# The third layer's feed-forward loop run once per token half, with the start of the next attention made beside its second half

**Profiler page.** The page is one execution under the profiler, slowest core; times in us unless marked ns, Lnnn a source line. Parts: engine busy times, 40 slices in busy tenths (PEclk is TensorE's granted clock), DMA queues, the critical chain, the costliest instruction groups (busy, mean ns, idle before and its releaser), DMA issues. The chain is left out here.

```text
span 947.0 us, 15412 instructions
## 1 busy us (share of the span) xinstructions
PE 731.6 (77%) x5675; PEld 486.6 (51%) x5679; DVE 729.3 (77%) x1283; ACT 507.7 (54%) x787; POOL 289.7 (31%) x350
## 2 busy tenths in 40 slices
PE   5976647777776638965769999925988859899997
PEld 4763313333332226744558888821322225788886
DVE  5998669999999967988866654378788684787776
ACT  1495358788778837842544454334555643333332
POOL 2800067666666630001000000016778840000000
PEclk9979855555555559986879999975899988999999
DMA  9358135655556411120000019926200011111101
GB/s 316 120 113 170 39 78 84 106 101 101 101 101 112 87 26 22 34 39 7 1 0 1 1 31 154 86 58 143 53 19 2 3 52 34 51 51 46 39 18 45
DMA packets 150075, 62.67 MB, mean 66 GB/s; under 512 B 118896, under 2 KB 145648, under 8 KB 150000
## 3 DMA queue, kind: packets, MB, share of 16 engines
q1 hardware_dynamic: 148784, 61.39, 31.4%
q10 hardware_dynamic: 1216, 0.30, 0.1%
HBM read 26.67 MB, written 7.41 MB: 36 GB/s over the span
## 5 line engine op out<-in xcount | busy, mean ns | idle before, releaser
L1011 ACT ACTIVATE a_probs_pair<-banks,a_bias,a_qscale 128x1024 uint8<-128x1024 f32 x128 | 154.4, 1208 | 40.6 <-DVE a_bias L1059 34.5
L1055 DVE TENSOR_REDUCE a_top<-banks 128x1 f32<-128x1024 f32 x128 | 155.6, 1216 | 10.1 <-PE banks L910 10.1
L894 POOL CAST a_probsT<-a_probs_pairT 128x1024 bf16<-128x1024 uint8 x128 | 128.5, 1042 | 55.7 <-DMA a_probs_pairT<-a_probs_pair 28.8
L910 PE MATMUL banks<-kT,a_qT 48*128 48x512 bf16 x256 | 77.5, 605 | 56.2 <-ACT a_probs_pair L1011 53.6
L2113 ACT ACTIVATE a_e<-banks 128x1024 f32<-128x1024 f32 x64 | 65.0, 1023 | 48.8 <-PE banks L2046 47.7
L1969 POOL TENSOR_TENSOR w2T<-a_e 128x512 f32<-128x512 f32 x64 | 82.2, 1303 | 25.9 <-ACT a_e L2113 25.8
L2162 DVE TENSOR_REDUCE a_negtop<-banks 128x4 bf16<-128x1024 f32 x64 | 75.5, 1212 | 15.1 <-PE banks L2034 15.0
L910 PEld LDWEIGHTS banks<-kT,a_qT 48*128 48x128 bf16 x256 | 13.3, 101 | 92.1 <-ACT a_probs_pair L1011 83.6
L921 PEld LDWEIGHTS banks<-v,a_probsT 128*128 128x128 bf16 x1024 | 35.5, 105 | 45.2 <-POOL a_probsT L894 22.6
L2407 DVE SCALAR_TENSOR_TENSOR x<-banks,f_comb,x 128x256 f32<-128x256 f32 x128 | 55.6, 477 | 0.2 <-PE banks L2294 0.2
L2263 PE MATMUL banks<-f_xT_high,f_w_high 128*128 128x512 f32 x136 | 53.8, 395 | 0.0
(11 more groups left out here) (312 smaller groups left out, 1891.0 us busy)
## 6 DMA issues: line engine op xcount, KB each, us to landing
f_w_raw<-in_L_ffn_experts_gate_up SPq DMA_DIRECT2D x16, 256.0 KB, 2.7
k_parts_dram<-a_kop SPq DMA_DIRECT2D x4, 768.0 KB, 10.7
a_kop<-k_parts_dram SPq DMA_DIRECT2D x2, 1536.0 KB, 23.3
q_parts_dram<-a_parts SPq DMA_DIRECT2D x32, 96.0 KB, 2.0
w2T<-q_parts_dram SPq DMA_DIRECT2D x16, 192.0 KB, 3.7
w2T<-in_L_ffn_w_gating SPq DMA_DIRECT2D x2, 1024.0 KB, 11.7
f_w_raw<-in_L_ffn_experts_down SPq DMA_DIRECT2D x16, 128.0 KB, 2.7
x<-in_x SPq DMA_DIRECT2D x2, 512.0 KB, 5.3
```

The lines of the kernel that those rows point to most:

```text
L894: nc.gpsimd.tensor_copy(aT[:, k % NV, e_, :, :].rearrange("p c q -> p (c q)"), twoT[:, k % NA, :, :].rearrange("p c q -> p (c q)").bitcast(U8)
L910: mm = nc.tensor.matmul(bank[2 * (u % NS) + c][:, :], qT[rows, j % 2, h, :], m.kT[rows, h, :], start=True, stop=True)
L1011: nc.scalar.activation(two[:, k % NA, :].bitcast(U8).rearrange("p (n two) -> p n two", two=2)[:, :, u % 2], m.two_banks[u % NS][:, :], ACT ...
L1055: nc.vector.tensor_reduce(top[:, at], m.two_banks[u % NS][:, :], X, ALU.max, negate=True).then_inc(s_top, 1)
```

**Starting point.**

| | us |
|---|---|
| median of 3 runs (lowest to highest) | 949.29 (948.76 to 953.27) |
| the profiled execution | 948.79 |
| its span | 947.0 |
| TensorE busy | 731.6 (77%) |
| VectorE busy | 729.3 (77%) |
| ScalarE busy | 507.7 (54%) |
| GpSimd busy | 289.7 (31%) |

**Computes.**

```python
x = x + _L2_xattn_ref(_layernorm(x), ctx, mask)
# ffn2: MLP_DIM = 2048, weights decoded from 4 bits to fp32
x_ = _layernorm(x)
gate = jnp.einsum('th,nh->tn', x_, Wg)
up = jnp.einsum('th,nh->tn', x_, Wu)
x = x + jnp.einsum('tn,hn->th', gelu(gate) * up, Wd)
# attention3: 8 heads over the 64 tokens of a sequence, so 8 x 8 rows of 256
qh = _layernorm(x).reshape(B, 8, 8, 256)     # kh = vh = ctx.reshape(B, 8, 8, 256)
qk = jnp.einsum('bhdq,bhdl->bhql', qh, kh) * 8 ** -0.5
sm = jax.nn.softmax(qk, axis=-1)
x = x + gamma * jnp.einsum('bhql,bhdl->bhdq', sm, vh).reshape(B, 64, 256)
x = x + _L3_ffn_ref(_layernorm(x), ...)
```

**Change tried.**

`ffn2` takes all 16 chunks for half 0 and then all 16 for half 1, so the weights of each chunk are split twice, once for each half. The result of half 0 is complete after the first 16 units. A new class `Attention3Input` holds what the start of `attention3` needs, and `ffn2` works it in beside its second half: the norm of half 0 at units 16 and 17, the split into parts at units 17 to 20, the way through DRAM after the keys have gone theirs, the first eight `top` products at units 22 to 29, and the turning of their maxima at unit 31. `attention3` starts with `top` product 8; the norm of half 1 is taken into its loop, and GpSimd splits the tiles of half 1 after `exp` products 2, 6, 10 and 14.

```diff
+class Attention3Input:
+
+
+    UT = H3
+    KR = NC3 * N3
+
+    def __init__(self, nc, ctx, sems, m):
+        def sb(name, shape, dt=F32):
+            return ctx.enter_context(nc.sbuf_tensor(name, shape, dt))
+
+        self.nc, self.m = nc, m
+        late = m.packed[:, 2, :].bitcast(F32).rearrange("p (j n) -> p j n", n=D)
+        early = m.packed[:, 0:2, :].rearrange("p g n -> p (g n)").bitcast(BF16)
+        self.norms = [Norm(nc, ctx, sems, f"a3_{half}", late[:, half * HT:(half + 1) * HT, :]) for half in range(HALVES)]
+        self.parts = [sb("a3_parts", [P, HT, NC3, D], BF16)]
+        self.neg = sb("a3_negtop", [P, NT * H3, 4], BF16)
+        self.negT = sb("a3_negtopT", [4 * H3, NT, P], BF16)
+        self.first = early.rearrange("p (u n) -> p u n", n=D)
+        self.repeats = [c for c in range(NC3) if Q_PARTS[c] in Q_PARTS[:c]]
+        self.at = [Q_PARTS.index(i) for i in range(3)]
...
+    def split(self, dve, j):
+        nc, xn = self.nc, self.norms[0].xn[:, j, :]
+        dve.wait_ge(self.norms[0].s_xn, j + 1)
+        for n, c in enumerate(self.at[:2]):
+            nc.vector.tensor_copy(self.parts[0][:, j, c, :], xn).then_inc(self.s_parts, 1)
+            dve.wait_ge(self.s_parts, 3 * j + n + 1)
+            nc.vector.tensor_tensor(xn, xn, self.parts[0][:, j, c, :], ALU.subtract).then_inc(self.s_chain, 1)
+            dve.wait_ge(self.s_chain, 2 * j + n + 1)
+        nc.vector.tensor_copy(self.parts[0][:, j, self.at[2], :], xn).then_inc(self.s_parts, 1)
+
...
+    def top_scores(self, pe, i, two_banks):
+        u = self.row_of(i)
+        if i % self.UT == 0:
+            pe.wait_ge(self.s_qop[i // self.UT], 32)
+        for e_ in range(2):
+            rows = slice(e_ * S, e_ * S + self.KR)
+            for qh in range(2):
+                mm = self.nc.tensor.matmul(two_banks[:, e_ * 512 + qh * D:e_ * 512 + (qh + 1) * D],
+                                           self.queries(rows, u)[:, qh * P:(qh + 1) * P], self.m.kop[rows, u, :], start=True, stop=True)
+        mm.then_inc(self.s_s, 1)
+
...
 
-def ffn2(nc, sems, m, bank):
+def ffn2(nc, sems, m, bank, following):
 
     NF = F2 // P
     SLOTS = 3
-    UNITS = [(f, half) for f in range(NF) for half in range(HALVES)]
+    UNITS = [(f, half) for half in range(HALVES) for f in range(NF)]
     NU = len(UNITS)
     ALL = slice(None)
+    TOPS = NF + 6
+    TURN = TOPS + H3 + 1
...
+                for j in range(HT):
+                    following.store_queries(sp, j)
+                    following.load_queries(sp, j)
+                following.tops_of(sp, 0)
                 sp.wait_ge(s_kop, 64)
+                for j in range(HT):
+                    sp.wait_ge(following.s_qop[j], 32)
+                sp.wait_ge(following.s_row[0], 32)
...
-                    pe.wait_ge(s_wl, 2 * (f + 1))
+                    pe.wait_ge(s_wl, 2 * (n + 1))
...
-                for half in range(HALVES):
-                    transpose_norm(nc, pe, norms[half], m.ident, (bank[4 + 2 * half], bank[5 + 2 * half]), s_xT[half])
+                transpose_norm(nc, pe, norms[0], m.ident, (bank[4], bank[5]), s_xT[0])
                 gate_up(0)
+                transpose_norm(nc, pe, norms[1], m.ident, (bank[6], bank[7]), s_xT[1])
                 for n in range(NU):
                     if n + 1 < NU:
                         gate_up(n + 1)
+                    if TOPS <= n < TOPS + H3:
+                        if n == TOPS:
+                            pe.wait_ge(s_kop, 64)
+                            pe.wait_ge(s_x, HALVES)
+                        else:
+                            pe.wait_ge(following.s_top, n - TOPS)
+                        following.top_scores(pe, n - TOPS, m.two_banks[2])
+                    if n == TURN:
+                        following.turn_tops(pe, 0, bank[4])
                     down(n)
...
-                def weights_high(f):
-                    if f >= SLOTS:
-                        act.wait_ge(s_down, HALVES * (f - SLOTS + 1))
-                    for to, of in chunk(f):
-                        nc.scalar.copy(w.high((ALL, f % SLOTS, to)), of).then_inc(s_wh, 1)
-
-                weights_high(0)
-                for half in range(HALVES):
-                    norms[half].scalar(nc, act, m.eps)
-                for half in range(HALVES):
+                def weights_high(n):
+                    if n >= SLOTS:
+                        act.wait_ge(s_down, n - SLOTS + 1)
+                    for to, of in chunk(n % NF):
+                        nc.scalar.copy(w.high((ALL, n % SLOTS, to)), of).then_inc(s_wh, 1)
+
+                def turned_high(half):
                     act.wait_ge(s_xT[half], 1)
                     for k in range(KD):
                         nc.scalar.copy(xT.high((ALL, k, slice(half * HTOK, (half + 1) * HTOK))),
                                        bank[4 + 2 * half + k][:, :]).then_inc(s_xh, 1)
+
+                weights_high(0)
+                for half in range(HALVES):
+                    norms[half].scalar(nc, act, m.eps)
+                turned_high(0)
                 weights_high(1)
                 for n, (f, half) in enumerate(UNITS):
                     act.wait_ge(s_gu, n + 1)
@@ -1808,20 +1944,41 @@
                     if n >= 2:
                         act.wait_ge(s_down, n - 1)
                     nc.scalar.copy(hs.high((ALL, n % 2)), h[:, n % 2, :]).then_inc(s_hh, 1)
-                    if half and f + 2 < NF:
-                        weights_high(f + 2)
-                    if half and 1 <= f <= NT:
+                    if n == 0:
+                        turned_high(1)
+                    if n + 2 < NU:
+                        weights_high(n + 2)
+                    if n % 2 == 0 and 2 <= n <= 2 * NT:
+                        j = n // 2 - 1
                         for c in repeats:
-                            act.wait_ge(s_cp, 3 * (f - 1) + K_PARTS[c] + 1)
-                            nc.scalar.copy(c_parts[:, f - 1, c, :], c_parts[:, f - 1, at_first[K_PARTS[c]], :]).then_inc(s_again, 1)
+                            act.wait_ge(s_cp, 3 * j + K_PARTS[c] + 1)
+                            nc.scalar.copy(c_parts[:, j, c, :], c_parts[:, j, at_first[K_PARTS[c]], :]).then_inc(s_again, 1)
+                    if n == NF:
+                        following.norms[0].scalar(nc, act, m.eps)
+                    if NF < n <= NF + HT:
+                        following.repeat(act, n - NF - 1)
...
                 for half in range(HALVES):
-                    norms[half].vector(nc, dve, m.x_all[:, half * HT:(half + 1) * HT, :])
+                    norms[half].vector_stats(nc, dve, m.x_all[:, half * HT:(half + 1) * HT, :])
+                norms[0].vector_rstd(nc, dve)
+                for j in range(HT):
+                    norms[0].vector_xn(nc, m.x_all, j)
                 weights_low(0)
...
+                norms[1].vector_rstd(nc, dve)
+                for j in range(HT):
+                    norms[1].vector_xn(nc, m.x_all[:, HT:, :], j)
+                turned_low(0)
                 weights_low(1)
...
-                    if half and f + 2 < NF:
-                        weights_low(f + 2)
-                    if half == 0 and 1 <= f <= NT:
-                        split_context(f - 1)
...
+                    if n == 0:
+                        turned_low(1)
+                    if n + 2 < NU:
+                        weights_low(n + 2)
+                    if n % 2 and n < 2 * NT:
+                        split_context(n // 2)
+                    if n == NF:
+                        add(0)
+                        dve.wait_ge(s_x, HALVES)
+                        following.norms[0].vector_stats(nc, dve, m.x_all)
+                    if n == NF + 1:
+                        following.norms[0].vector_rstd(nc, dve)
+                        for j in range(HT):
+                            following.norms[0].vector_xn(nc, m.x_all, j)
+                    if NF < n <= NF + HT:
+                        following.split(dve, n - NF - 1)
+                    if TOPS <= n < TOPS + H3:
+                        following.top(dve, n - TOPS, m.two_banks[2])
+                    if n == TURN:
+                        following.turned(dve, 0, bank[4])
+                add(1)
+
+
+def attention3(nc, sems, m, bank, given):
...
+    SPLIT_LATE = (2, 6, 10, 14)
+    NORM_LATE = 3
 
     products = []
     for i in range(AHEAD + NP):
         if i >= AHEAD:
             products.append(("exp", i - AHEAD))
-        if i < NP:
+        if UT <= i < NP:
             products.append(("top", i))
-        if i % UT == 1 and 1 <= i // UT <= NT:
+        if i % UT == 1 and 2 <= i // UT <= NT:
             products.append(("turn", i // UT - 1))
     place = {p: n % NB for n, p in enumerate(products)}
     with ExitStack() as ctx:
         def sb(name, shape, dt=F32):
             return ctx.enter_context(nc.sbuf_tensor(name, shape, dt))
 
...
                 lay_values(0)
-                for j in range(HT, NT):
```

(204 more changed lines are left out.)

58 lines of the change are left out of this document (5 added, 53 removed).

**Forecast.** It took TensorE to bound `ffn2` and latency the start of `attention3`; -24 + 24 + 4 + 3 + 3 + 3 - 1.5 gave +11.5 us, so 960.5 us, range 951 to 971.

**After the run.** The edit cost 1.6% of the run time.

The changed kernel takes 966.89 us (median of four runs, 962.85 to 968.30), the kernel before beside it 950.14 us (948.76 to 953.27): a ratio of 1.0164, 95% interval 1.0141 to 1.0187. It is slower by about 17 us. The profiled execution has a span of 964.6 us, against 947.0.

What follows compares the result with a forecast made beforehand.

Steps and rivals of the forecast that it cites:

- What bounds `ffn2`: Units of `ffn2`: TensorE is the bound, busy 132.4 of 133.9 us, so splitting each chunk twice fits beside the matmuls.
- What comes off: Start of `attention3`: the 35 us from the last unit to the first exp product become about 11, -24 us.
- The arrival of the operands: Second half of `ffn2`: keys issued at 559.5 land at about 607, the queries of tile 0 at about 610.
- The length of the wait: First top product, ahead of down(22): TensorE reaches it at 585 and stands for some 24 us.
- The pause at unit 17: Unit 17 of `ffn2`: the pause from the norm's table loads falls inside TensorE's wait; no separate size given.
- Eight products beside the units: Second half of `ffn2`: the eight top products add 4 us.
- The lowered clock after the wait: TensorE after its wait at the first top product: a lowered clock adds 3 us.
- The maxima's way through DRAM behind the last unit: Behind unit 31: 5.4 us from issue to exp, of which about 3 shows.
- An earlier start of the first unit: Start of `ffn2`: the first unit starts earlier and gives back 1.5 us.
- The loop of `attention3`: Loop of 107.3 us: GpSimd, already busy for 87.3, gets 10 us of splitting, +3 us.
- The way in which it could have been faster: Keys arrive in 30 us, the product stands only 5 us, time about 942 us; chance of faster 0.08.

**Why the kernel became slower, and what the prediction had right and wrong.**

**The forecast and the result.** The forecast was 960.5 us, with a range of 951 to 971, because TensorE would wait at the first maxima product; 966.9 were measured. The direction and the place of the wait were right. The terms summed up to 11.5 us more than before, and the trace has 17.6.

**The main cause.** In the changed kernel the first of the eight maxima products stands in TensorE's order ahead of the down product of unit 22, and TensorE stood there for 19.2 us until the queries had landed. With operands that need no transfer in those eight products, and all else kept, the kernel took 945.0 us instead of 966.9; with the keys sent 25 us earlier and the full output, 948.6. The step between the gelus of units 23 and 24 is 25.4 us in the changed kernel and 4.7 in both of these.

**What bounds `ffn2`: right.** The prediction held that TensorE bounds its units and that splitting the weights twice fits beside the matmuls. With the unit order alone changed the kernel took 950.8 us against 950.9, at 4.18 us a unit.

**What comes off: right.** It put the way from the end of `ffn2` to the first exp product at 35 us before and 11 after, a gain of 24. It was 34.8 us (622.9 to 657.7) and became 11.7 (659.4 to 671.1). From the first statistics of `attention3` to that product alone it is 7.9 us instead of 32.0, a gain of 24.1; the other 1.0 us is lost at the end of `ffn2` and counted below.

**The arrival of the operands: right in kind, too early.** It counted 47 us of key traffic from the issue and 3 us more for the queries. The traffic was as counted (563.5 to 610.9, 47.4 us), but the queries were in place 14 us after their own store was issued, and the first product ran at 615.8 instead of 610. Of these 5.8 us, 3.4 are the later start of the whole stage and 0.6 the issue of the keys. The rest is mostly the way of the queries, sized at 3 us behind the keys: it took 4.7, because the store landed 0.7 us after the last of the key traffic (611.65) and its load then took 4.0 (611.67 to 615.63), no more than on a free queue before the change (634.53 to 638.52). The store itself stood behind the keys, as these issues of the changed kernel show:

```profile
601.82 2.67 SPq L1722 DMA_DIRECT2D q_parts_dram<-a_parts  x4
611.67 0.83 SPq L1730 DMA_DIRECT2D w_packed<-q_parts_dram  x2
612.60 1.81 SPq L1722 DMA_DIRECT2D q_parts_dram<-a_parts  x4
616.51 0.83 SPq L1730 DMA_DIRECT2D w_packed<-q_parts_dram  x2
```

A load is issued when its store has landed. The first store was issued while the keys were still loading and took 9.9 us; the second, with the keys through, 3.9. With the keys sent early the first store again took 10.6 us behind them (577.90 to 588.45), so this goes with the keys and not with the unit. The Trainium skill, DMA: Bandwidth & Descriptors, section Queues, rings and completion order, says that each DMA engine takes the descriptors of a ring in order; by that rule a small transfer behind a large one inherits its time, and the trace agrees.

**The length of the wait: 24 us forecast, 19.2 measured, in part by luck.** The forecast had TensorE reach the first maxima product at 585. It came at 596.6: 3.4 us by the later start of the stage and 8.2 by slower units before it. This delay was larger than that of the queries, so the wait came out shorter than forecast. Late start, slower units and wait together took 30.8 us where the forecast had 24, and this is what the sum lacked; the smaller terms missed by up to 2 us each and all but cancel.

**The pause at unit 17: its effect right, its size missed.** The prediction named a pause for the norm and let it fall inside the wait. From unit 16 to unit 23 the units took 37.4 us instead of 29.3, and since the arrival of the queries was fixed, these 8.2 us only shortened the wait. They became visible once the wait was gone: without it the same stretch still takes 37.4 us. They have two parts. At unit 17 the gelu came 8.8 us after the one before it; ACT in the changed kernel:

```profile
563.42 1.28 ACT L120 ACT_TABLE_LOAD   x1
566.40 0.30 ACT L120 ACTIVATE a_ln_std<-a_ln_moments,eps 128x4 f32<-128x4 f32 x1 [1.69 <-DVE a_ln_moments L101]
566.71 1.28 ACT L1942 ACT_TABLE_LOAD   x1
568.01 0.60 ACT L1942 ACTIVATE f_gelu<-banks 128x512 f32<-128x512 f32 x1
```

ACT loads the table for the square root, waits 1.69 us for the moments, loads the gelu table again, and only then takes a gelu whose input had long been there. DVE comes to the product of that gelu at 568.6, and TensorE stands 3.3 us. Behind this stand the granted clock was 0.59 from 570.8 to 574.9; it held nothing up, as TensorE then waited 0.5 us for DVE again. The Trainium skill, ScalarE: Activation LUTs, section What ACT_TABLE_LOAD costs, puts 1283 ns on the load and 1380 ns on a drain with it. The load is 1.28 us here, but the gelu starts 0.02 us behind it, so no such drain is seen, and the measurement decides.

The second part: at units 17 to 20 ScalarE repeats parts of a tile of the queries ahead of the next unit's gelu, and before that it waits for VectorE to make the first of them. At unit 17:

```profile
573.38 1.19 ACT L1713 COPY a_parts<-a_parts 128x256 bf16<-128x256 bf16 x3 [2.58 <-DVE a_parts L1701]
574.48 0.59 ACT L1942 ACTIVATE f_gelu<-banks 128x512 f32<-128x512 f32 x1
...
577.22 0.39 PE L1896 MATMUL banks<-f_w_high,f_h_high 128*128 128x256 f32 x1 [0.49 <-DVE f_h_low L2010]
```

TensorE had done with the input of that gelu at 567.5. The wait for the part is 2.6 us there, as the norm's application comes first on VectorE, and the gelu comes 6.5 us after the one before it. At units 18 to 20 it is 1.1 us, and the gelus come 5.0 us apart. TensorE, which was busy throughout before the change, waits for DVE 0.5 us in each of these four. In the kernel that sends the keys early, units 4 to 10 have the same steps on VectorE for the context, but ScalarE repeats those parts one unit later and does not wait: 4.7 us a unit. So about 0.3 of the 0.8 us a unit seem to come from the place of the repeats and 0.5 from the load on VectorE; no run moved the repeats alone.

**The smaller terms.** Eight products beside the units: 4 us predicted, 4.2 measured (a unit with one is 4.71 us instead of 4.18). The lowered clock after the wait: 3 predicted, about 1.5 measured (the step of 25.4 us less 19.2 of wait and 4.7 of unit); the granted clock was 0.73 over the first 6.3 us behind the wait and 1.00 after that. The maxima's way through DRAM behind the last unit: 3 predicted, 1.0 measured (3.8 us instead of 2.8 from the last matmul to the first statistics of `attention3`), since it runs beside the last down product and the sum. An earlier start of the first unit: 1.5 predicted; it was 0.7 and gone by unit 16. The loop of `attention3`: 3 predicted, 4.4 measured; GpSimd is busy for 99.6 us in it instead of 90.1, and the loop took 3.9 to 5.0 us more than before in every run that keeps the splitting there. Why the loop takes up just that much was not tried.

**What the forecast missed altogether.** The changed kernel's trace enters `ffn2` 3.4 us later, after the same instructions. With the products put back into `attention3`, and the same buffers and semaphores as in the changed kernel, a trace entered at 474.9 us, with the unit order alone at 475.3, before the change at 475.0; the three kernels with the products beside the units entered at 477.8, 478.3 and 478.4. With one trace of each, it is not settled whether this belongs to the change. Counted from the entry on, the changed kernel is 14.2 us longer than the one before, by the medians 16.8; without the wait it is 6.5 us shorter, by the medians 5.8; with the keys sent early 3.1 and 2.2. So, as an estimate, 0.7 to 2.6 us of the late entry are in the medians too.

**The way in which it could have been faster** asked for keys that arrive in 30 us. They take 47 to 49 us, from the first store's issue to the last landing, in every trace here; the wait goes away when they are sent earlier, not faster.

**Where the gain went.** Without the wait, the 24 us taken from the start of `attention3` are paid for by 8.2 in units 16 to 23, 4.2 for the products, 4.4 in the loop and 1 at the end of `ffn2`. That leaves 6, as measured: 945.0 against 950.9 us.

**What to carry to other kernels.**

Work put ahead of a bound engine's next instruction is only as early as its slowest operand: write down when each operand lands, counted from its issue and with all that is in the same queue, before choosing the slot. A consumer moved forward past its producer's transfer does not save time but takes the whole engine with it. And price the filler too: beside an engine that is fully busy, the norm, its table loads, the parts and the extra products cost 12 us of the 24 they saved.

**What the runs showed that I had not expected.**

- A 384 KB store behind the key loads took 9.9 and 10.6 us to land, against 3.2 us for the same store before the change (631.32 to 634.53), where it ran on a free queue.
- The two issues that spread one row of ones over the keys kept the queue of SyncE for 15 to 16 us in every kernel; the store of the queries, where it came behind them, was issued 0.1 us after they ended (601.71 and 601.82 in the changed kernel).
- With the wait removed, VectorE was busy for 26.7 of 37.6 us beside the products (71%) and TensorE for all of it; from the gelu of unit 18 to that of unit 21, with the parts on VectorE and their repeats on ScalarE, VectorE was busy 80% and ScalarE 62%, and TensorE stood 0.5 us in each unit. An in-order engine that is not full still holds up the bound one when its filler, or its wait for the filler of another, lies between two steps of the chain.
